# Sharing one 32-column stationary between values and denominators of two attention heads

## The diff under test

One stationary of 32 columns now holds, for every head, its 8 value columns (at 0 or 8, by the head's parity) and 8 columns of ones (at 16 or 24); the two heads of a pair add into one half of the bank and the next pair into the other half. `weigh` therefore makes 8 matmuls where it made 16. Values and denominators now lie in the same column half of the bank, on different partitions; so for each batch entry SyncE writes the copied bank to DRAM in two transfers, waits for them, and reads values and denominators back in two transfers (`VD`). `reciprocal_of` waits for those. The regrouping of batch entries 0 to 5 stands before the loads of weight chunks 2 and 3 in SyncE's order, that of 6 and 7 behind them. On VectorE `gate_hidden(0, 0)` moves ahead of the last reciprocals.

```diff
--- before.py
+++ after.py
@@ -80,7 +80,6 @@
         negm = sb("negm", [128, 2, 2, 4, 2])
         identr = sb("identr", [128, 128], f32r)
         W3P = sb("W3P", [128, 2, 128])
-        sums = sb("sums", [128, 160])
         osb = sb("osb", [128, 2, 4, L])
         rden = sb("rden", [128, 2, L])
 
@@ -103,7 +102,8 @@
 
 
         CR = VA[:, :, :].rearrange("p (k b) t -> p k b t", k=2)
-        VZ = [flat(t[:, :, :, :])[:, 0:1280].rearrange("p (k g c) -> p k g c", k=2, g=4) for t in (CT, OT)]
+        VZ = [flat(t[:, :, :, :])[:, 0:1024].rearrange("p (k g a c) -> p k g a c", k=2, g=4, a=4) for t in (CT, OT)]
+        VD = [flat(t[:, :, :, :])[:, 1024:1536] for t in (CT, OT)]
         KHI, KLO = (KVP[:, 2 * r:2 * r + 2, :].rearrange("p a n -> p (a n)").bitcast(f32r) for r in range(2))
         PR = [KVP[:, i // 2, (i % 2) * 512:(i % 2) * 512 + 512] for i in range(8)]
         KF = OT[:, :, :, :].rearrange("p k b t -> p (k b t)")
@@ -143,6 +143,7 @@
 
         aq_dram = scratch("aq_dram", [6, B, L])
         ak_dram = scratch("ak_dram", [6, B, L])
+        od_dram = scratch("od_dram", [B, 4, 2, 2, 16, L])
 
 
         names = """ctx_in cr_in ct_in consts_in kern_in attn_in msk_in mask_in router_in
@@ -150,7 +151,7 @@
             dstep kt_ps diag_done sk_ps skb_done kq_done kv_done y_ps yx_done ot_part ot_ps x1_done
             kp_ps k_t k_done k_hi k_lo k_in vp_ps v_t v_b v_done vz_zero vz_done aux_done aux_low aux_out aux_in zeroed const_set
             xs_done xr_done xq_t xq_done qT_ps qT_done f_ps ys_done yr_done x2_done q_ps q_done q_hi q_lo
-            s_ps s_used nm_done aux_ps q2_done e_ps p_done pv_done ov_done
+            s_ps s_used nm_done aux_ps q2_done e_ps p_done pv_done ov_done od_out
             rden_done x3_done xt_ps xt_done xth_done xtl_done l_ps l_done l_exp cb_done
             cbt_ps cbt_done cbt_zero whi_done wlo_done
             guc_g guc_u guc_c sil_done t_done h_done hhi_done hlo_done down_half down_done y_done out_done""".split()
@@ -159,6 +160,7 @@
         T_in = [sem(f"T_in{j}") for j in range(4)]
         q_in = [sem(f"q_in{j}") for j in range(4)]
         w_in = [sem(f"w_in{j}") for j in range(2)]
+        vd_in = [sem(f"vd_in{j}") for j in range(2)]
 
         block = stack.enter_context(nc.Block())
 
@@ -267,11 +269,25 @@
                     sp.wait_ge(S["wlo_done"], c - 1)
                 sp.dma_start(WST[r], wpack[ds(c, 1), :, :].rearrange("c p n -> (c p) n")).then_inc(w_in[r], 16)
 
+            def regroup(b):
+
+                sp.wait_ge(S["ov_done"], b + 1)
+                for r in range(2):
+                    sp.dma_start(od_dram[b, :, r].rearrange("g t c q -> g (t c) q"), OV[b % 2][:, r * L:(r + 1) * L]).then_inc(S["od_out"], 16)
+                sp.wait_ge(S["od_out"], 32 * (b + 1))
+                need(sp, "x3_done", 3 * (b - 1) + 1 if b > 1 else 0)
+                for t in range(2):
+                    sp.dma_start(VD[b % 2][:, t * L:(t + 1) * L], od_dram[b, :, :, t].rearrange("g r c q -> (g r) c q")).then_inc(vd_in[b % 2], 16)
+
             sp.wait_ge(S["vp_ps"], 4)
             load_w(0, 0, True)
             load_w(1, 1, True)
+            for b in range(B - 2):
+                regroup(b)
             for c in range(2, 4):
                 load_w(c, c % 2)
+            regroup(B - 2)
+            regroup(B - 1)
             with sp.Fori(1, NCH // 4) as i:
                 for r in range(4):
                     load_w(4 * i + r, r % 2)
@@ -386,7 +402,8 @@
             def take_ov(b):
 
                 act.wait_ge(S["pv_done"], 4 * b + 4)
-                need(act, "x3_done", 3 * (b - 1) + 1 if b > 1 else 0)
+                need(act, "od_out", 32 * (b - 1))
+                need(act, "x3_done", 1)
                 act.activation(OV[b % 2], PS[:, 6, :], ACT.Copy).then_inc(S["ov_done"], 1)
 
             take_q2(0)
@@ -478,8 +495,6 @@
             power(2, slice(4, 8))
             clear(QS)
             pool.memset(NM[:, :, :, :, :].rearrange("p s a h c -> p (s a h c)").bitcast(f32), 0.0).then_inc(S["zeroed"], 1)
-            after(pool, pool.memset(sums[:, :], 0.0), "const_set", 3)
-            pool.memset(sums[:, :].rearrange("p (a c) -> p a c", a=4)[:, :, 0:HD1], 1.0).then_inc(S["const_set"], 1)
 
             pool.wait_ge(S["aux_done"], 6)
             for rows, src, high in ((AQ[:, 2:4, :], mtmp[:, 0:1, :], AQ[:, 0:1, :]), (AK[:, 1:4:2, :], mtmp[:, 1:2, :], AK[:, 0:1, :])):
@@ -551,15 +566,20 @@
             pool.wait_ge(S["v_done"], 4)
             pool.wait_ge(S["k_lo"], 4)
             for r in range(2):
-                pool.memset(VZ[r].rearrange("p k g c -> p (k g c)"), 0.0).then_inc(S["vz_zero"], 1)
+                pool.memset(VZ[r].rearrange("p k g a c -> p (k g a c)"), 0.0).then_inc(S["vz_zero"], 1)
             pool.wait_ge(S["vz_zero"], 2)
+            for r in range(2):
+                for s in range(2):
+                    half = VZ[r].rearrange("p k g (e s) c -> p (k g e) s c", s=2)
+                    pool.memset(half[:, :, s, 16 + HD1 * s:16 + HD1 * s + HD1], 1.0).then_inc(S["vz_zero"], 1)
 
             def spread_v(b):
 
                 need(pool, "pv_done", 4 * b - 4)
-                for k in range(2):
-                    dst = VZ[b % 2][:, k, :, :].rearrange("p g (a c) -> p g a c", a=4)[:, :, :, 0:HD1]
-                    pool.tensor_copy(dst, VA[:, 2 * b + k, :].rearrange("p (g a d) -> p g a d", g=4, a=4)).then_inc(S["vz_done"], 1)
+                for s in range(2):
+                    dst = VZ[b % 2].rearrange("p k g (e s) c -> p (k g e) s c", s=2)[:, :, s, HD1 * s:HD1 * s + HD1]
+                    src = VA[:, 2 * b:2 * b + 2, :].rearrange("p k (m s d) -> p (k m) s d", s=2, d=HD1)[:, :, s, :]
+                    pool.tensor_copy(dst, src).then_inc(S["vz_done"], 1)
 
             def negate_max(o):
 
@@ -574,7 +594,7 @@
 
                 pool.wait_ge(S["rden_done"], 2 * b + 2)
                 r = b % 2
-                n = OV[r][:, 0:L]
+                n = VD[r][:, 0:L]
                 after(pool, pool.tensor_tensor(n, n, rden[:, r, :], ALU.mult), "x3_done", 3 * b + 2)
                 after(pool, pool.tensor_tensor(n, n, MB[:, b, :], ALU.mult), "x3_done", 3 * b + 3)
                 pool.tensor_tensor(X[:, b, :], X[:, b, :], n, ALU.add).then_inc(S["x3_done"], 1)
@@ -831,9 +851,9 @@
             def reciprocal_of(b, half):
 
                 t = slice(half * 128, half * 128 + 128)
-                dve.wait_ge(S["ov_done"], b + 1)
+                dve.wait_ge(vd_in[b % 2], 32 * (b // 2) + 32)
                 need(dve, "x3_done", 3 * (b - 1) + 1 if b > 1 else 0)
-                dve.reciprocal(rden[:, b % 2, t], OV[b % 2][:, L + half * 128:L + half * 128 + 128]).then_inc(S["rden_done"], 1)
+                dve.reciprocal(rden[:, b % 2, t], VD[b % 2][:, L + half * 128:L + half * 128 + 128]).then_inc(S["rden_done"], 1)
 
             for o in range(2):
                 for p in range(4):
@@ -933,9 +953,9 @@
             split_weights(0)
             dve.wait_ge(S["x3_done"], 3 * (B - 1) + 1)
             statistics(late_b[:3])
+            gate_hidden(0, 0)
             reciprocal_of(B - 1, 0)
             reciprocal_of(B - 1, 1)
-            gate_hidden(0, 0)
             gate_hidden(0, 1)
             dve.wait_ge(S["x3_done"], 3 * B + 1)
             statistics(late_b[3:])
@@ -1109,21 +1129,19 @@
                 b, first = o // 2, o % 2 == 0 and a == 0
                 if first:
                     pe.wait_ge(S["vz_done"], 2 * b + 2)
+                    pe.wait_ge(S["vz_zero"], 6)
                     need(pe, "ov_done", b)
                 pe.wait_ge(S["p_done"], 8 * o + 4 * a + 4)
                 q = 2 * (o % 2) + a
                 for k in range(2):
-                    for part in range(2):
-                        for g in range(4):
-                            w = VZ[b % 2][:, k, g, 32 * q:32 * q + 32] if part == 0 else sums[:, 32 * q:32 * q + 32]
-                            last = mm(PS[32 * g:32 * g + 32, 6, part * L:(part + 1) * L], w, PR[4 * a + g][:, k * L:(k + 1) * L],
-                                      start=(first and k == 0 and part == 0), stop=(q == 3 and k == 1), skip_group_check=True)
+                    for g in range(4):
+                        last = mm(PS[32 * g:32 * g + 32, 6, (q // 2) * L:(q // 2 + 1) * L], VZ[b % 2][:, k, g, q, :], PR[4 * a + g][:, k * L:(k + 1) * L],
+                                  start=(first and k == 0), stop=(q == 3 and k == 1), skip_group_check=True)
                 last.then_inc(S["pv_done"], 1)
 
             pe.wait_ge(S["k_in"], 16 * 48)
             pe.wait_ge(S["aux_in"], 16 * 32)
             pe.wait_ge(S["zeroed"], 5)
-            pe.wait_ge(S["const_set"], 4)
             for p in range(4):
                 max_pair(0, p)
             max_pair(1, 0)
```

## The computation

```python
x = x + tanh(g_xattn[1]) * _L1_xattn_ref(_layernorm(x), ctx_2048, mask, mask, Wq, bq, Wk, bk, Wv, bv)
...
q = q.reshape(b, HEADS, HEAD_DIM, t)          # 8, 16, 8, 256; k and v likewise
dot = einsum('bhdt,bhds->bhts', q, k) / sqrt(HEAD_DIM)
dot = mask * dot - (1.0 - mask) * NEG
amap = softmax(dot, axis=-1) * mask
out = einsum('bhts,bhds->bhdt', amap, v)
```

## Baseline

| | before |
| --- | --- |
| median of 3 runs (lowest to highest) | 498.95 us (498.83 to 509.11) |
| the profiled execution: its time, its span | 494.46 us, 492.6 us |
| busy over the span: PE, DVE, ACT, POOL | 409.6, 312.4, 172.5, 148.3 us |
| attention, 192 to 306 us (114 us): PE, DVE, ACT busy | 103.66, 71.90, 62.58 us |
| granted TensorE clock at 192 to 230, 230 to 268, 268 to 306 us | 0.87, 1.00, 0.96 |
| `weigh` matmuls (L1119), share of the chain that ended last | 13% |
| one row maximum on DVE (L828), one exponential on ACT (L378) | 1218 ns, 597 ns |

### Its profile

One profiled execution on the slowest core, in us unless ns is written; L12 is line 12 of the kernel. 1 busy time (PEld: TensorE's weight loads), 2 busy tenths in 40 slices (PEclk: granted clock), 3 DMA queues, 4 the chain that ended last, 5 costly groups with the idle time before them and its releaser, 6 DMA issues.

```text
span 492.6 us, 7568 instructions
## 1 busy us (share of the span) xinstructions
PE 409.6 (83%) x2880; PEld 279.6 (57%) x2880; DVE 312.4 (63%) x443; ACT 172.5 (35%) x294; POOL 148.3 (30%) x156
## 2 busy tenths in 40 slices
PE   0479697958570898989888899998899999999995
PEld 0344243724230655555555555556688888888884
DVE  5989768989870845555666658536745444454445
ACT  1400000354221345455565554233444244243231
POOL 3926457274335001112122216114223033032010
PEclk9999889876796579888999999899999999999999
DMA  7802530004553461000000000111013013021002
GB/s 252 292 12 57 109 71 9 0 0 65 85 112 92 92 93 55 1 1 1 1 1 2 1 1 19 59 37 39 0 39 111 3 39 111 0 75 37 0 0 85
DMA packets 15836, 25.39 MB, mean 52 GB/s; under 512 B 2776, under 2 KB 9152, under 8 KB 15680
## 3 DMA queue, kind: packets, MB, share of 16 engines
q1 hardware_dynamic: 13760, 23.42, 19.1%
q10 hardware_dynamic: 2048, 1.58, 1.0%
HBM read 17.56 MB, written 1.15 MB: 38 GB/s over the span
## 4 chain that ended last, share of the span: by engine, by line
PE 63%; DVE 21%; ACT 5%; DMA 4%; SPq 3%; issue 2%; POOL 1%; DVEq 0%
PE PS L1119 13%; PE PS L1103 7%; PE PS L1206 6%; PE PS L1207 6%; PE PS L1208 6%; DVE XN L646 5%; ACT KVP L378 3%; PE PS L1222 3%; PE PS L1224 3%; PE PS L1223 3%; PE PS L1078 3%; PE PS L997 2%; PE PS L999 2%; PE PS L998 2%; DVE bst L629 2%
## 5 line engine op out<-in xcount | busy, mean ns | idle before, releaser
L828 DVE TENSOR_REDUCE negm<-PS 128x4 f32<-128x1024 f32 x64 | 77.0, 1218 | 66.1 <-PE PS L1078 65.3
L378 ACT ACTIVATE KVP<-PS 128x512 f32<-128x512 f32 x128 | 71.3, 597 | 73.1 <-PE PS L1103 71.0
L596 POOL TENSOR_TENSOR KS<-C,QS 128x768 fp32r<-128x768 f32 x17 | 31.4, 1848 | 120.0 <-ACT QS L425 120.0
L1103 PE MATMUL PS<-Q,KS 30*128 30x256 f32 x256 | 51.0, 346 | 12.0 <-ACT KVP L378 12.0
L1078 PE MATMUL PS<-KS,QS 30*128 30x256 f32 x256 | 43.6, 344 | 15.3 <-DMA QS<-LO 12.5
L1206 PE MATMUL PS<-HI,QS 128*128 128x512 f32 x136 | 53.5, 393 | 0.0
L1207 PE MATMUL PS<-LO,QS 128*128 128x512 f32 x136 | 53.3, 392 | 0.0
L1208 PE MATMUL PS<-HI,KS 128*128 128x512 f32 x136 | 52.9, 389 | 0.0
L911 DVE TENSOR_TENSOR KVP<-KVP,PS 128x512 f32<-128x512 f32 x34 | 23.3, 686 | 46.1 <-PE PS L1208 45.4
L1103 PEld LDWEIGHTS PS<-Q,KS 30*128 30x128 f32 x256 | 31.0, 197 | 35.4 <-ACT KVP L378 19.0
L438 ACT ACTIVATE QS<-osb 128x512 fp32r<-128x512 f32 x34 | 21.5, 632 | 84.4 <-DVE osb L914 84.4
(11 more groups left out here) (174 smaller groups left out, 749.5 us busy)
## 6 DMA issues: line engine op xcount, KB each, us to landing
C<-wpack_in SPq DMA_DIRECT2D x17, 448.0 KB, 3.2
KS<-KVP SPq DMA_DIRECT2D x48, 64.0 KB
T<-kpad_in SPq DMA_DIRECT2D x16, 128.0 KB, 5.2
QS<-HI SPq DMA_DIRECT2D x32, 64.0 KB
X<-x_in SPq DMA_DIRECT2D x2, 512.0 KB, 5.4
VA<-ctxT_in SPq DMA_DIRECT2D x1, 1024.0 KB, 8.5
CT<-ctxT_in SPq DMA_DIRECT2D x1, 1024.0 KB, 13.7
C<-ctx_in ACTq DMA_DIRECT2D x1, 1024.0 KB, 15.5
```

The costliest lines, as they stand in the source:

```text
L378: act.activation(PR[i], PS[:, 4 + i % 2, :], ACT.Exp).then_inc(S["p_done"], 1)
L828: dve.tensor_reduce(negm[:, o % 2, p // 2, g:g + 2, :], banks(g, 2).rearrange("p (g h s) -> p g h s", g=2, h=2), AX.X, ALU.max, negate=Tru ...
L1103: last = mm(PS[:, 4 + i % 2, k * L:(k + 1) * L], KS[j][rows, a0 + a, b2, k * 128:(k + 1) * 128], Q2[rows, o % 2, a, :], start=True, stop=True)
```

## Timing with the edit

Change in run time: +7.6%.

The kernel became slower: 539.59 us in the median of 4 runs (534.87 to 543.51), where the kernel before took 500.79 us beside it (498.83 to 509.11). The ratio is 1.0757, with a 95% interval of 1.0612 to 1.0902. The ratios with intervals leave out executions that fell into a slower state, so they differ a little from the quotients of the medians. The profiled executions have spans of 533.0 and 492.6 us; their difference, 40.4 us, is what the rows have to account for.

A forecast was written before the change was run, and what follows sets the result against it. The prediction took TensorE's chain of waits to set the pace in the attention. Its sum was 499 - 29.8 (halved `weigh` matmuls) + 3 (waits) + 9.5 (entry 6's trip), about 482 us, range 474 to 492 us.

The forecast's parts named there:

- the step that failed: Attention: half of the matmuls go with the same shape, so each of 32 `weigh` calls loses 0.93 us, 29.8 us in all.
- the 3 us set aside for waits: Attention octets: ScalarE and VectorE work fits the shortened octet only tightly, so 3 us of the gain is taken off.
- The estimate of 6.8 us an octet: Attention: octets of about 8.7 us shrink to 6.8 us, which ScalarE's 5.7 us and VectorE's maxima of 4.9 us fit.
- The round trip in the steady octets: Between bank copy and reciprocal: a trip of likely about 5 us has about 7 us there, so it mostly hides.
- The rival that the prediction put up: Trip takes 10 us, VectorE stalls some 3 us six times, last trip costs 15 us: about 505 us.
- some 9.5 us come back there: Before the last octet: entry 6's 5 us trip behind weight loads delays reciprocals, leaving TensorE idle some 9.5 us.

## Looking back

### Why the prediction was wrong

**The main cause.** The prediction was 482 us and the kernel took 539.59. With half of the matmuls of `weigh` gone, TensorE's granted clock stayed at the low level, 0.50 of full speed, through the attention up to its last octet (eight heads, two calls of `weigh`). The prediction took the duration of a matmul from the kernel before and subtracted half of them: 32 calls of `weigh` at 0.93 us less each, 29.8 us. That is the step that failed. It needs the clock of the kernel before, where the granted clock was 0.87 to 1.00 in this stage. After the change it was 0.50, a call with half the matmuls took 1.86 us as it had with all of them, and an octet took 10.83 us instead of 8.70. The steady part of the attention, from the first to the 27th of the 32 calls, became 20.7 us longer where it should have become some 21 us shorter (26 steps of 0.93 us, less the 3 us set aside for waits).

Three runs show that the matmul count is the cause. With each matmul of `weigh` issued twice in the kernel after, the clock came back to 1.00, the octet to 8.70 us and the time to 515.66 us from 539.59. With half of the matmuls of `weigh` taken out of the kernel before (half of the keys left out), and no transfer added, the clock fell to 0.50 and the time rose to 522.42 us against 501.33. And a burst of 30 dense matmuls put ahead of the attention of the kernel after lifted the clock only for the first four calls and a part of the fifth; the time was 537.12 us.

**What the octet would have been.** The estimate of 6.8 us an octet was right for the clock it assumed: in the stretch behind the burst, at full clock, an octet of the changed kernel took 6.98 us and a call 1.00, 0.86 us less than before. The 0.18 us above the estimate make 2.9 us over 16 octets, near the 3 us set aside for waits; the octets of that stretch have no reciprocals yet, so those were not tried at full clock.

**How the level rose and fell in the rows.** Both kernels start the attention at 0.50. In the kernel before, the first call of `weigh`, at the low level, is one unbroken run of 3.57 us (from 173.10 us), and the next call, at 179.07, takes 1.86 us, so the level has risen in between. It falls at times later on (a call of 3.31 us at 201.21), and again the next call is short. With each matmul twice the same happens: 3.57 us from 172.80, then 1.86. In the changed kernel a call at the low level lasts only 1.86 us between groups of scores and waits for single exponentials of 0.26 us, and none of the first 27 was followed by a rise. The Trainium skill, page "TensorE: Matmul & The Clock Gate", section "What's actually happening", says that the low clock is the engine's default state and that activity releases it, with two levels, 1.2 and 2.4 GHz; the levels agree with the 0.50 and 1.00 here. But what the trace calls busy did not tell which level was granted: TensorE shows 19.22 of 20 us busy at 0.50 and 17.74 of 20 us at 1.00. The same page's section "HAM oscillation — how this bites in real kernels" tells of waits on transfers that let the clock fall. No such wait lies between the first and the 27th call of the changed kernel, where the longest wait of a score matmul was 0.3 us, so the steady loss is not of that kind. At the end of the attention one agrees with it: with each matmul twice, TensorE waited 12.9 us for the layer norm that stood behind the regrouping; four dense matmuls in a row took 1.04 us ahead of this wait and 1.89 us behind it.

**The round trip in the steady octets.** It was forecast to hide, and it did: apart from 0.7 us for the last one, VectorE waited for a regrouping once, for batch entry 6, and with the old matmul count the octets were as long as before with it. The rival that the prediction put up, which leads to 505 us, was half right: the stall at each steady reciprocal did not occur, but the trip of entry 6 did take 10.4 us and delay its reciprocals by 14.1 us, where the rival had 10 and 15. That the time came out on its side has another reason, the clock.

**The end of the attention.** The forecast had some 9.5 us come back there, as entry 6's transfers stand behind two weight loads and the trip takes 5 us. The wait was the forecast one, but the trip was mis-sized: it took 10.4 us for entry 6 (336.82 to 347.24) and 8.6 for entry 7 (367.90 to 376.48). The reciprocals of entry 6 started 24.2 us behind the 27th call (323.10 to 347.26), where the kernel before had 10.0 (293.18 to 303.20): 14.1 us later, not 9.5. That the end as a whole came out near the forecast, 12.6 us more between the 27th and the last call and 2.1 us less behind it, is partly luck: the layer norm that follows was 1.8 us shorter, which the forecast did not have, and no run tells why the rest was 2.1 us shorter. Between kernels with the same number of matmuls the regrouping costs more there: 14.8 us with half of them (43.11 against 28.35) and 18.9 us with all of them (49.39 against 30.51). In the second pair 5.3 us of it are TensorE's, from the transposes to the last call, at the low clock behind the wait. Placing entry 6's regrouping ahead of the loads, with the old matmul count, cut VectorE's wait from 15.7 to 9.1 us.

**A term that the sum did not have.** TensorE waited 23.2 us instead of 12.5 for the first query rows, so that the attention began 9.3 us later. The regrouping (the round trip through DRAM) is not needed for it, since the kernel before with half of the matmuls shows it as well (23.2 us), and the kernel after with each matmul twice does not (12.6). No run told what makes these transfers slower, so the cause stays open; 9.3 of the 40.4 us by which the profiled spans differ belong to it. It does not explain the low clock: all these kernels enter at 0.50, and behind the same wait of 23.2 us the burst lifted the clock, which then fell all the same.

### What to carry to other kernels

A row's duration of a matmul holds only at its granted clock: where a change takes matmuls out of a stage, price it at both levels (here 6.98 and 10.83 us an octet, around the 8.70 of the kernel before), and read the clock row of the profile first when the result is in. A quick test of such a loss is to issue the remaining matmuls twice in a way that leaves the result alone; if that is faster, the work was not the limit. Whether a few dense extra matmuls in every octet would hold the clock and keep part of the shorter octet was not tried. A round trip through DRAM is free only where its consumer has other work for its time, here 8.6 to 10.4 us, so look at the last one, not at the steady ones.

### What was not expected of the hardware

Removing matmuls from an engine that sets the pace made it slower, at nearly the same recorded busy share over the kernel (82% after, 83% before).

The transfers that build the key and query rows from SBUF to SBUF ran at two rates from one program to another. Windows from 120 to 150 us, ahead of any changed instruction on TensorE (columns as above); the kernel before, then the kernel after:

```profile
120.00:150.00 30.00, 18.95 (x71) 7.77 (x68) 22.75 (x47) 6.38 (x9) 13.11 (x11) 0.89 0.51 96
```

```profile
120.00:150.00 30.00, 18.14 (x62) 7.21 (x60) 21.27 (x46) 6.38 (x9) 12.98 (x12) 0.85 0.54 68
```

At nearly the same DMA share it is 96 against 68 GB/s. The half-matmul kernel and the one with the burst also show 68, the kernels with each matmul twice 95. The lower rate comes with the programs of about 500 TensorE instructions fewer (2362 to 2391 matmuls recorded, against 2873 to 2880); that is a coincidence among six kernels and no shown cause.
